# Turning the layer-norm rows by DMA and applying both norms on GpSimd in a fused transformer block

## The diff under test

GpSimd applies both norms (as a multiply and an add per row) in place of ScalarE. ScalarE then writes the scaled hi half of the normed row into a row buffer, VectorE the lo half beside it, and one transposing DMA per tile (128 rows of 1024 float16) on SyncE's queue writes both halves turned into `xT` or `x2T`. The row buffers share memory with the q and k halves (for x) and with the hidden activations (for x2); `x2T` becomes a buffer of its own. The TensorE transposes of x and x2 go (except for sequence 0), and their slots stay empty. The statistics of the next sequence move from slots 90 to 99 to slots 69 to 78, and the loads of the next x, and their place in the queue, earlier. The transposes of the inverse denominators (`DEN_SLOT`) and their read come two slots later.

```diff
@@ -59,30 +59,30 @@
           + [(w, g, 4) for g in range(1, 3) for w in ("q", "k")] + [("pos", 0, 1)] + [(w, HG - 1, 4) for w in ("q", "k")]
-          + [("v", 0, 4)] + [g for t in range(1, TT) for g in (("v", t, 4), ("x2T", t - 1, 1))]
-          + [("x2T", TT - 1, 1), ("router", 0, 4)]
+          + [("v", 0, 4)] + [g for t in range(1, TT) for g in (("v", t, 4), ("none", 0, 1))]
+          + [("none", 0, 1), ("router", 0, 4)]
           + [(w, j, 4) for j in range(IB) for w in ("gate", "up")]
-          + [("down", 0, 4), ("xT", 0, 1), ("xT", 1, 1), ("down", 1, 4), ("xT", 2, 1), ("xT", 3, 1)]
...
@@ -91,7 +91,7 @@
-    def __init__(self, groups, slots, route_pace, route_now, route_late, scatters, scores=None, stats=(90, 93, 96, 99)):
+    def __init__(self, groups, slots, route_pace, route_now, route_late, scatters, scores=None, stats=(69, 72, 75, 78)):
         ends, at = {}, 0
@@ -117,6 +119,8 @@
         self.ln1 = {slot + 10 - t: t for t, slot in enumerate(stats)}
+        self.hi1 = {slot + 1: t for slot, t in self.ln1.items()}
+        self.lo1 = {slot + 2: t for slot, t in self.ln1.items()}
@@ -136,9 +140,9 @@
 PV_SLOT = {base + 24: q for q, base in enumerate(QUARTER)}
-DEN_SLOT = {base + 21: q for q, base in enumerate(QUARTER)}
+DEN_SLOT = {base + 23: q for q, base in enumerate(QUARTER)}
 SPREAD_SLOT = {base + 17: q for q, base in enumerate(QUARTER)}
-READ_SLOT = {base + 22: q for q, base in enumerate(QUARTER)}
+READ_SLOT = {base + 24: q for q, base in enumerate(QUARTER)}
 ATT_SLOT = {base + 27: q for q, base in enumerate(QUARTER)}
@@ -402,6 +404,15 @@
+        def x_row(t):
+            return c["rows_" + ("q", "k")[t // 2]][:, t % 2, :, :].rearrange("p h n -> p (h n)")
+
+        def x2_row(t):
+            return c["rows_h"][:, t, :, :].rearrange("p h n -> p (h n)")
+
+        def turned(name, t):
+            return c[name + "_both"][:, :, :, t * P:(t + 1) * P].rearrange("p h k t -> p (h k) t")
+
         def stack(eng, name, n, half):
@@ -445,13 +456,30 @@
                 b = i - 2
-                sp.wait_ge(done["xT"], (i + 1) * TT)
+                if in_first(i):
+                    sp.wait_ge(done["xT"], TT)
+                else:
+                    sp.wait_ge(x_rows, i * TT)
                 if fin:
                     if fin:
-                        sp.wait_ge(done["x2T"], b * TT + t + 1)
+                        sp.wait_ge(x2_rows, b * TT + t + 1)
                     sp.dma_start(c["xin"][:, t, :], x_v[i + 1][:, t, :]).then_inc(xin_loaded[t], 16)
+
+            def turn_x(s):
+
+                sp.wait_ge(done["v"], s * TT)
+                for t in range(TT):
+                    sp.wait_ge(x_rows, (s - 1) * TT + t + 1)
+                    sp.dma_start(turned("xT", t), x_row(t), transpose=True).then_inc(x_turned, 16)
+
+            def turn_x2(b):
+
+                need(sp, gu_done, b * 2 * IB)
+                for t in range(TT):
+                    sp.wait_ge(x2_rows, b * TT + t + 1)
+                    sp.dma_start(turned("x2T", t), x2_row(t), transpose=True).then_inc(x2_turned, 16)
@@ -465,22 +493,28 @@
                     sp.dma_start(x2n_v[b], c["x2n"][:, :, :]).then_inc(x2n_stored, 16)
+                    turn_x2(b)
+                if nxt and not in_first(i):
+                    load_next(i, fin)
                 if attn:
                     stacks(i)
-                if nxt:
+                if in_first(i):
                     load_next(i, fin)
-                if in_first(i):
                     stacks(i)
                     place_maxima(i - 1, 3)
+                if nxt and not in_first(i):
+                    turn_x(i + 1)
                 if proj:
                     store(b, 0)
+                if in_first(i):
+                    turn_x(i + 1)
                 if proj:
@@ -557,23 +591,23 @@
                     if k == 0 and kind == "q" and m == 0:
-                        pe.wait_ge(xT_ready, (s + 1) * TT)
+                        if in_first(s):
+                            pe.wait_ge(xT_ready, TT)
+                        else:
+                            pe.wait_ge(x_turned, s * TT * 16)
                     off = (kind == "k") * D + m * P
                     last = product(pe, bank[:, :], both(c["xT"], ALL, k, blk), both(c["wqkv"], ALL, k, slice(2 * D, 3 * D)), k == 0, k == DK - 1)
-                elif kind == "x2T":
-                    pe.wait_ge(ln2_normed, s * TT + m + 1)
+                elif kind == "router":
+                    if k == 0:
+                        pe.wait_ge(x2_turned, (s + 1) * TT * 16)
                     for j in range(DK):
-                        last = pe.transpose(bank[:, j * P:(j + 1) * P], c["x2n"][:, m, j * P:(j + 1) * P], ident)
-                elif kind == "router":
-                    pe.wait_ge(x2T_ready, s * TT + k + 1)
-                    for j in range(DK):
-                        last = product(pe, bank[:, k * E:(k + 1) * E], both(c["xT"], ALL, j, slice(k * P, (k + 1) * P)),
+                        last = product(pe, bank[:, k * E:(k + 1) * E], both(c["x2T"], ALL, j, slice(k * P, (k + 1) * P)),
                                        both(c["rwT"], ALL, j, ALL), j == 0, j == DK - 1)
                     w = c["sgT"] if kind == "gate" else c["suT"]
-                    last = product(pe, bank[:, :], both(w, ALL, k, blk), both(c["xT"], ALL, k, ALL), k == 0, k == DK - 1)
+                    last = product(pe, bank[:, :], both(w, ALL, k, blk), both(c["x2T"], ALL, k, ALL), k == 0, k == DK - 1)
                 elif kind == "pos":
@@ -730,6 +764,18 @@
+            def row_hi(s, t):
+                if t == 0:
+                    act.wait_ge(stacked[0], s * STACK_DMAS * 16)
+                act.wait_ge(ln1_normed, s * TT + t + 1)
+                act.activation(x_row(t)[:, 0:D], c["xin"][:, t, :], ACT.Copy, scale=XS).then_inc(x_rows_hi, 1)
+
+            def row2_hi(s, t):
+                if t == 0:
+                    need(act, done["down"], s * TT)
+                act.wait_ge(ln2_normed, s * TT + t + 1)
+                act.activation(x2_row(t)[:, 0:D], c["x2n"][:, t, :], ACT.Copy, scale=XS).then_inc(x2_rows_hi, 1)
+
             def h_hi(s, m):
@@ -790,10 +836,10 @@
                         first_keys()
-                    if nxt and slot in plan.ln1:
-                        norm1(i + 1, plan.ln1[slot])
-                    if fin and slot in plan.ln2:
-                        norm2(i - 2, plan.ln2[slot])
+                    if nxt and slot in plan.hi1:
+                        row_hi(i + 1, plan.hi1[slot])
+                    if fin and slot in plan.hi2:
+                        row2_hi(i - 2, plan.hi2[slot])
                     if fin and slot == plan.last_h:
@@ -1058,6 +1103,16 @@
                     dve.scalar_tensor_tensor(x1, bank[:, :], 0.5 / (HS * WS), x1, ALU.mult, ALU.add).then_inc(out_ready, 1)
+
+            def row_lo(s, t):
+                dve.wait_ge(x_rows_hi, (s - 1) * TT + t + 1)
+                hi, lo = x_row(t)[:, 0:D], x_row(t)[:, D:2 * D]
+                dve.scalar_tensor_tensor(lo, c["xin"][:, t, :], XS, hi, ALU.mult, ALU.subtract).then_inc(x_rows, 1)
+
+            def row2_lo(s, t):
+                dve.wait_ge(x2_rows_hi, s * TT + t + 1)
+                hi, lo = x2_row(t)[:, 0:D], x2_row(t)[:, D:2 * D]
+                dve.scalar_tensor_tensor(lo, c["x2n"][:, t, :], XS, hi, ALU.mult, ALU.subtract).then_inc(x2_rows, 1)
@@ -1234,6 +1293,16 @@
+            def norm1(s, t):
+                pool.wait_ge(rstd1_ready, (s * TT + t + 1) * 3)
+                pool.tensor_scalar(c["xin"][:, t, :], c["xin"][:, t, :], c["mv1"][:, t, 1:2], c["mv1"][:, t, 0:1],
+                                   ALU.mult, ALU.add).then_inc(ln1_normed, 1)
+
+            def norm2(s, t):
+                pool.wait_ge(rstd2_ready, (s * TT + t + 1) * 3)
+                pool.tensor_scalar(c["x2n"][:, t, :], c["xres"][:, t, :], c["mv2"][:, t, 1:2], c["mv2"][:, t, 0:1],
+                                   ALU.mult, ALU.add).then_inc(ln2_normed, 1)
+
             def qk_lo(s, kind, m):
@@ -1267,8 +1336,12 @@
                         scales2(i - 2, plan.scale2[slot])
+                    if fin and slot in plan.ln2:
+                        norm2(i - 2, plan.ln2[slot])
                     if nxt and slot in plan.scale1:
                         scales1(i + 1, plan.scale1[slot])
+                    if nxt and slot in plan.ln1:
+                        norm1(i + 1, plan.ln1[slot])
                     if (not isinstance(i, int) or i > 2) and slot in plan.scatter:
@@ -1607,12 +1680,16 @@
             c["rwT"] = pair("rwT", [P, DK, E])
-            for n in ("wo", "sgT", "suT", "sdT", "xT", "aT", "hT"):
+            for n in ("wo", "sgT", "suT", "sdT", "aT"):
                 c[n] = pair(n, [P, 4, 512])
-            splits = {}
+            for n in ("xT", "x2T"):
+                c[n + "_both"] = sb(n, [P, 2, DK, SEQ], F16)
+                c[n] = [c[n + "_both"][:, half, :, :] for half in range(2)]
```

(53 more changed lines are left out.)

## The computation

```python
x = x + attn(layernorm(x), Wqkv, bqkv, Wo, bo)      # softmax over the query axis of the masked scores
x = x + moe(layernorm(x), router_w, e_bias, W_gate, W_up, W_down, shared_gate, shared_up, shared_down)

def layernorm(x):   # no weights
    return (x - mean(x)) / sqrt(var(x) + 1e-5)

def attn(x):
    q, k, v = split(x @ Wqkv + bqkv)                # 16 heads of 32
    p = softmax(masked(k @ q.T / sqrt(32)))
    return (p @ v) @ Wo + bo

def moe(x):
    idx, w = router(x @ router_w.T)                 # 4 of 32 experts per token
    y = experts(x, idx, w)                          # silu(x Wg) * (x Wu) Wd, gathered and added back
    return y + silu(x @ shared_gate.T) * (x @ shared_up.T) @ shared_down.T
```

## Where the time went without the edit

| | before |
|---|---|
| time, median of 3 runs | 2326.51 us (2326.07 to 2328.6) |
| profiled execution, own time | 2326.34 us |
| its span | 2324.6 us |
| TensorE matmuls busy | 93% of the span |
| ScalarE busy | 69% |
| VectorE busy | 65% |
| GpSimd busy | 45% |
| mean granted TensorE clock | 0.982 |

### Profiler output for the unedited kernel

One profiled execution on the slowest core, in us unless ns is written; L12 is line 12 of the kernel. 1 busy time (PEld: TensorE's weight loads), 2 busy tenths in 40 slices (PEclk: granted clock), 3 DMA queues, 4 the chain that ended last, 5 costly groups with the idle time before them and its releaser, 6 DMA issues. The chain is left out here.

```text
span 2324.6 us, 42103 instructions
## 1 busy us (share of the span) xinstructions
PE 2163.0 (93%) x13964; PEld 1125.3 (48%) x13964; DVE 1515.0 (65%) x5010; ACT 1599.2 (69%) x3889; POOL 1036.2 (45%) x1496
## 2 busy tenths in 40 slices
PE   7779999999999999999999999999998877999997
PEld 3334444444444444444444444444444435666664
DVE  5654767676666666666676767676667665767664
ACT  5457787868686868686777777777777524666664
POOL 4223144343434344444444343434343635777785
PEclk9889999999999999999999999999999998999998
DMA  7022222222222222222222222222212026999996
GB/s 238 15 70 62 59 68 66 69 68 66 74 62 69 69 62 68 64 65 64 65 65 65 65 65 64 65 65 65 65 47 83 29 100 182 248 247 249 243 249 126
DMA packets 158361, 222.39 MB, mean 96 GB/s; under 512 B 37824, under 2 KB 91168, under 8 KB 158144
## 3 DMA queue, kind: packets, MB, share of 16 engines
q1 hardware_dynamic: 128512, 176.79, 25.4%
q0 software_dynamic: 28672, 42.12, 8.9%
q10 hardware_dynamic: 960, 0.79, 0.1%
HBM read 112.65 MB, written 56.46 MB: 73 GB/s over the span
## 5 line engine op out<-in xcount | busy, mean ns | idle before, releaser
L764 ACT ACTIVATE junk<-junk,nmax 128x512 f32<-128x512 f32 x960 | 541.1, 576 | 144.1 <-DVE nmax L1072 142.4
L1072 DVE CUSTOM_DVE_ANT_0 junk<-scores,maskrow 128x512 f32<-128x512 f32 (+3 forms) x1024 | 464.4, 486 | 208.2 <-PE scores L600 188.0
L754 ACT ACTIVATE probs<-scores_T 128x512 f32<-128x512 f32 x640 | 376.9, 606 | 55.0 <-PE scores_T L617 54.7
L1248 POOL TENSOR_SCALAR_AFFINE_SELECT probs<-probs 128x256 f32<-128x256 f32 x512 | 195.1, 417 | 329.3 <-ACT probs L754 328.9
L1256 POOL DMA_INDIRECT slots_dram<-rec,idx x256 | 263.9, 1031 | 112.7 <-issue 80.3
L600 PE MATMUL scores<-stack_k,stack_q 96*128 96x512 f16 (+3 forms) x1024 | 248.9, 304 | 36.9 <-DVE nmax L1072 34.8
L617 PE MATMUL scores_T<-stack_q,stack_k 97*128 97x512 f16 (+3 forms) x1024 | 246.7, 303 | 30.7 <-ACT probs L754 29.5
L1241 POOL TENSOR_TENSOR split_q<-glu,split_q 128x512 f16<-128x512 f32 x64 | 76.3, 1192 | 384.9 <-ACT split_q L701 384.9
L764 ACT ACTIVATION_READ_ACCUMULATOR junk<-junk,nmax 128x1 f32 x960 | 204.9, 213 | 0.0
L220 PE MATMUL dense<-xT_hi,wqkv_hi 128*128 128x512 f16 x512 | 196.5, 384 | 1.5 <-DVE xT_lo L1043 1.5
L221 PE MATMUL dense<-xT_lo,wqkv_hi 128*128 128x512 f16 x512 | 195.6, 382 | 0.0
(11 more groups left out here) (292 smaller groups left out, 5433.5 us busy)
## 6 DMA issues: line engine op xcount, KB each, us to landing
stack_q<-split_q SPq DMA_DIRECT2D x384, 64.0 KB, 2.0
stack_k<-split_k SPq DMA_DIRECT2D x372, 64.0 KB, 2.2
out<-xres SPq DMA_DIRECT2D x67, 256.0 KB, 3.1
x2n<-in_x SPq DMA_DIRECT2D x64, 256.0 KB, 3.7
xres<-in_x SPq DMA_DIRECT2D x64, 256.0 KB, 3.0
x2n_dram<-x2n SPq DMA_DIRECT2D x16, 1024.0 KB, 4.3
stack_q<-in_W_gate SPq DMA_DIRECT2D x16, 512.0 KB, 3.6
stack_q<-in_W_up SPq DMA_DIRECT2D x16, 512.0 KB, 5.4
```

The lines of the kernel that those rows point to most:

```text
L754: act.activation(to, at, ACT.Exp, scale=SCALE / (QS * QS)).then_inc(exp_done, 1)
L764: last = act.activation(x, x, ACT.Exp, scale=-1.0, bias=c["nmax"][:, hg % 2, m:m + 1], accum_out=c["sums"][:, hg % 2, m:m + 1])
L1072: last = dve.tensor_tensor_reduce(out=c["junk"][:, JUNK_AT[f], at:at + cols], in0=ps["scores"][f % 2][:, at:at + cols], in1=c["maskrow"][: ...
L1248: last = pool.affine_select(out=blk, in_=blk, compare_op=ALU.is_ge, fill=0.0, base=0, pattern=[[0, 2], [1, P]], channel_multiplier=-1)
```

## Forecast, written ahead of the run

The prediction took TensorE to set the pace where the change acts. From 2326 us it took 55 for transposes and 15 for waits and added 15 for the ends, giving 2271; it predicted 2272 us, range 2250 to 2308.

## On the chip

Faster: a run takes 1.7% less time than it did.

The changed kernel takes 2287.36 us (2282.72 to 2290.15) against 2326.95 us before (median of four runs, 2326.07 to 2328.6): ratio 0.9827, 95% interval 0.9808 to 0.9846, so 39.6 us or 1.7% faster. Its profiled execution has a span of 2288.4 us and a mean granted TensorE clock of 0.971 (before 0.982).

What follows compares the result with a forecast made beforehand.

Steps and rivals of the forecast that it cites:

- Transposes: 55 us forecast: On TensorE, removing 32 transposes of x and x2 a turn saves 3.5 us, 55 us in all; sequence 0 keeps x's.
- Waits that go: 15 us forecast: TensorE's waits before down products and inverses' transposes: about 1 of 2.5 us a turn goes, 15 us more.
- in time it has: GpSimd takes eight norms a turn, about 1.2 us each by its nearest operation, in time it has.
- The DMA path: Turned rows travel as 256 KB a tile; a plain load lands in 3.7 us, no row prices a transposing one.
- the case for slower: Transposing DMAs take about 10 us, not 4, holding the queue: net 5 us lost in 15 turns, about 2400 us; chance 0.14.
- The ends: 15 us forecast: First and last two turns: the longer chain of norm, halves, DMA has little to hide behind, costing some 15 us.

## Afterwards

### Why the prediction was right, and where its sum was off

The forecast was 2272 us with a range of 2250 to 2308, and the kernel took 2287.4 us against 2326.95 before: right in direction and range, 15 us slower than the point. The main cause of the gain is that TensorE sets the pace of a turn and lost its transposes of x and x2 (3.76 us of a turn of 114.15 us) and two waits (2.45 us); about half of what that was worth was given back at once as a new wait for GpSimd (2.81 us a turn). That the sum came so close is partly luck: the new wait, 41 us that the forecast did not have, and transposes worth 17 us less than forecast stand against 31 us more of waits that went than forecast.

**Transposes: 55 us forecast.** The step was that 32 transposes hold TensorE 3.5 us a turn and that their time is the kernel's. They held it 3.76 us a turn before, so the size was right. With as many idle transposes put back on TensorE, at other places of its list and in a kernel whose new wait had been taken away, the time rose by 38.4 us and not 55: a turn grew by 2.51 us for 3.53 us of transposes, while 0.34 us of other waits and about 0.5 us of small distances between products closed up. The mechanism held; the price was about 70% of the occupancy.

**Waits that go: 15 us forecast, too small.** Of the waits ahead of the transposes of the inverse denominators and of the down products the forecast took 1 us a turn; all 2.45 us went, 32 us in 13 turns. With these transposes two slots later and nothing else, the kernel before fell by 19.2 us, nearly half of the whole gain. For the other wait the forecast's reason, that ScalarE gives up eight norms a turn, does not hold: with the norms back on ScalarE and all else as changed, the wait of the down products stayed away. It depends on where the statistics and norms of x stand: with the statistics back at slots 90 to 99, 36.8 us of it stood in ten turns, against 0.7 us of idle time there in the changed kernel.

**GpSimd takes the norms "in time it has": the step that failed.** Its busy share, 45% before and 50% after, allowed the eight norms, and each took only 0.8 us where 1.2 had been reckoned. But it works in order, and the change also moved the scales of the next x (the small operations that make a row's factors from its statistics) from behind one of the triangles to in front of it, among the scatters of the routing. A triangle is GpSimd's causal masking of the probabilities, for which TensorE's value products wait. There the triangle started at 1135.0 us although its input was there at 1130.2, and TensorE stood 2.94 us:

```profile
1136.60 2.36 PE L660 MATMUL o_ps<-probs,v 128*32 128x512 f32 x32 [2.94 <-POOL probs L1317]
```

This is 2.81 us a turn and 0.73 us more for the value products behind it, 46 us in 13 turns. With the scatters moved behind that triangle, and nothing else, the kernel took 2246.2 us, 41.1 us less, and the wait fell from 42.8 to 6.5 us. With the norms back on ScalarE it stayed (46.2 us) and the time was 2295.1 us: the norms are not what stood in the way.

**The DMA path: right.** A transposing DMA lands in 4.4 us where 4 was assumed, so the case for slower (10 us each) did not come about. It was not far off in kind: with the statistics at their old slots the queue waited for the rows and the placed maxima came late, and the kernel took 2373.9 us, slower than before. The Trainium skill, VectorE: DVE Perf Modes, section "The three transpose paths", gives a 128 x 128 bf16 transpose 390 ns on TensorE and 1309 ns by DMA, and the table in its section "Rules for kernel authors" prefers TensorE where PSUM will do. Here the trace shows 0.11 us from one float32 transpose on TensorE to the next and 4.4 us to landing for eight blocks of float16 by DMA; the slower path was still the better one, because its time lies on no engine that sets the pace. The page Advanced Engine Details and Errata of the Trainium skill, section "X-Bar Transpose (TRN2)", says that transposing DMAs are as fast as regular ones; the trace comes near, 4.4 us against 3.6 us for a plain load of the same 256 KB.

**The ends: 15 us forecast, about 18 by the records.** The step was that the longer chain of norm, halves and DMA has little to hide behind in the first and last two turns. The last two turns grew by 5.8 and 8.1 us, and the stretch ahead of turn 2's first output product by 0.7. The last two also lost their transposes of x2, some 4 us by the 3.76 us that all 32 of a turn took, so the longer chain cost about 18 us there. In the last turn TensorE waits 14.3 us for the turned x2; before, it waited 3.3 us for a lo half there. The second stage, which the forecast left as it was, took 4.9 us less, and the turn before the last two 3.7 us less, so that all that lies outside the 13 turns is 6 us longer; why the second stage is shorter stays open.

The sum again, as runs and records have it: -38 for the transposes, -19 for the inverses, -18 for the down products' wait (13 x 1.36), -9 for the scores' waits (13 x 0.68), +3 for waits for the placed maxima (13 x 0.22), +41 for the triangle, +6 outside the 13 turns, -34 us against 39.6 us measured. The terms overlap, so the agreement is no better than some microseconds. What the norms' move to GpSimd is worth by itself stays open: the kernel with the norms back on ScalarE was 0.3% slower, and the two intervals overlap.

### What to carry to other kernels

A busy share says whether an engine has room, not whether it is free at the moment when the engine that sets the pace wants it: before small work is moved onto a half-idle engine that works in order, or earlier in its list, look in the order of time for what then stands ahead of its critical results. Price work that is taken from the busiest engine by the distance between starts, and expect a part of it back as waits that it had covered. When a change brings less than its mechanism promises, compare the waits of the busiest engine first: here one line of that view, with 42.8 us, led to an edit that doubled the gain.

### What the runs showed of the hardware

After some of the waits for the triangle (7 of the 12 in 13 turns in the middle of the changed kernel), TensorE came back at the lower of its two clock levels. Windows of the changed kernel (us, then busy time and count of each engine, granted clock, DMA share, GB/s), two turns behind the same wait of 2.94 us:

```profile
1023.00:1030.00 7.00, 6.21 (x38) 2.07 (x39) 2.18 (x4) 1.40 (x3) 6.33 (x11) 0.53 0.38 72
...
1136.00:1140.00 4.00, 3.40 (x38) 1.46 (x39) 0.89 (x2) 1.32 (x3) 3.50 (x8) 1.00 0.36 70
```

At 0.53, near 1.2 GHz, the granted clock of the first is half that of the second, at 2.4 GHz, though TensorE had stood equally long ahead of both; where it fell, the 32 value products took up to 4.5 us instead of 2.36. What decides whether it falls, these runs do not show. The seven slow groups account for the 0.73 us a turn by which the value products grew, and with the wait gone they took what they took before: a wait of the pacing engine can cost more than its length. The lower level is seen in the last turn too, in the wait of 14.3 us, which ends at 1844.11 us, and behind it:

```profile
1836.00:1850.00 14.00, 5.89 (x62) 3.11 (x63) 3.16 (x15) 0.41 (x2) 0.00 (x0) 0.54 0.56 131
```

The transposing DMAs also raised the DMA packets from 158361 to 289302 for 32 MB more, nearly all of the added ones under 512 B, with little effect on the other transfers of these turns (the stacks land in 2.0 and 2.3 us, before in 2.0 and 2.2; the 1 MB store of the normed rows in 4.6 us, before in 4.3).
